# Edge stage of a graph network: the edge product one visit ahead, in two PSUM banks, with four places for the edge loads

**Profile.** How to read it: one execution, slowest core, us unless ns; L and a number is a source line. 1 busy time by engine, 2 the same in 40 slices (tenths; PEclk the granted TensorE clock), 3 DMA queues, 4 the chain that set the end, 5 groups by cost and what they waited for, 6 DMA issues and landing times. The chain is left out here.

```text
span 3234.7 us, 51863 instructions
## 1 busy us (share of the span) xinstructions
PE 2821.1 (87%) x13972; PEld 1940.0 (60%) x13973; DVE 2264.9 (70%) x4982; ACT 1419.5 (44%) x2839; POOL 79.4 (2%) x118
## 2 busy tenths in 40 slices
PE   4999999985999999688896979999977989878884
PEld 2544444442666666477784646676745777667673
DVE  5899999994223222789974447777758889588994
ACT  1455555552000100365552125666645566355552
POOL 0000010110000000000000001000000000000000
PEclk8999999997999999899998989999988999989997
DMA  2122333444333332433205521000033431333311
GB/s 69 51 91 91 112 122 120 130 150 147 120 113 128 121 111 94 150 113 117 90 26 171 170 68 20 0 0 0 0 107 106 127 110 50 124 116 110 99 50 40
DMA packets 195993, 302.02 MB, mean 93 GB/s; under 512 B 32997, under 2 KB 173332, under 8 KB 195892
## 3 DMA queue, kind: packets, MB, share of 16 engines
q1 hardware_dynamic: 184164, 254.31, 25.3%
q0 software_dynamic: 11728, 46.45, 4.0%
HBM read 252.71 MB, written 47.98 MB: 93 GB/s over the span
## 5 line engine op out<-in xcount | busy, mean ns | idle before, releaser
L1403 PE MATMUL ps<-h_att,t_p 125*125 125x257 f32 x3750 | 862.8, 389 | 93.5 <-DVE t_p L1357 63.4
L1403 PEld LDWEIGHTS ps<-h_att,t_p 125*125 125x125 f32 x3750 | 703.4, 191 | 245.4 <-DVE t_p L1357 105.3
L1261 ACT ACTIVATE t_e<-t_rrow,q 125x625 f32<-125x625 f32 x375 | 303.6, 810 | 282.7 <-DVE t_p L1357 279.7
L1357 DVE SCALAR_TENSOR_TENSOR t_p<-t_e,m_counts 125x625 f32<-125x625 f32 x375 | 299.1, 805 | 33.5 <-PE ps L1403 22.5
L1346 DVE TENSOR_TENSOR t_e<-t_e 125x1250 f32<-125x1250 f32 (+1 forms) x195 | 273.9, 1405 | 59.5 <-ACT t_e L1263 57.8
L829 PE MATMUL ps<-parts_a,a_ring 125*125 125x512 f16 x1250 | 281.1, 382 | 39.4 <-PEq L600 37.1
L1263 ACT ACTIVATE t_e<-t_rrow,q_slope 125x625 f32<-125x625 f32 x375 | 300.2, 801 | 0.0
L487 ACT ACTIVATE r_e<-ps 125x512 f32<-125x512 f32 x254 | 152.0, 598 | 325.7 <-PE ps L530 325.7
L425 DVE TENSOR_SCALAR marks<-t_iota,begin,key 125x1050 f16<-125x1050 uint16 x508 | 279.9, 551 | 0.1
L547 PE MATMUL ps<-r_e,dst_hot 125*42 125x257 f32 x1016 | 274.2, 392 | 0.0
L541 PE MATMUL ps<-marks,low_hot 125*128 125x504 f16 x1524 | 273.7, 314 | 0.0
(11 more groups left out here) (247 smaller groups left out, 4108.7 us busy)
## 6 DMA issues: line engine op xcount, KB each, us to landing
a_ring<-a_dram SPq DMA_DIRECT2D x100, 781.2 KB, 4.3
m_masks<-m_dram SPq DMA_DIRECT2D x75, 781.2 KB, 5.9
m_counts<-a_dram SPq DMA_DIRECT2D x75, 781.2 KB, 4.5
ea<-in_eaT SPq DMA_DIRECT2D x255, 125.0 KB, 2.1
a_dram<-a_out POOLq DMA_DIRECT2D x25, 781.2 KB, 3.9
m_dram<-m_out POOLq DMA_DIRECT2D x25, 781.2 KB, 3.9
gi_staged<-in_L_gnn_w SPq DMA_DIRECT2D x10, 512.0 KB, 5.9
xs<-in_x POOLq DMA_DIRECT2D x1, 3125.0 KB, 35.2
```

What stands on the lines that cost most here:

```text
L1261: act.activation(e[:, m, 0, c % 2, :], rrow[:, 0].rearrange("p j n -> p (j n)"), ACT.Exp, bias=k.q[:, c:c + 1])
L1357: dve.scalar_tensor_tensor(p[:, p_slot(g, c)], e[:, m, 0, c % 2, :].rearrange("p (j n) -> p j n", j=GB), 1.0, chunk(counts, c), ALU.min, A ...
L1403: mm = pe.matmul(k.ps[0:P, j, 0:D + 1], p[:, p_slot(g, c), j, :], k.h[:, c, :], start=(c == 0), stop=(c == NB - 1))
```

**Timings so far.**

| what | value |
|---|---|
| median of three runs | 3235.17 us |
| profiled execution, its own time | 3236.36 us |
| its span | 3234.7 us |
| TensorE busy, share of the span | 2821.1 us, 87% |
| VectorE busy | 2264.9 us, 70% |
| ScalarE busy | 1419.5 us, 44% |
| mean granted TensorE clock | 0.952 |
| first and last edge product (L529) | 62.4 us, 747.5 us |
| L467, f_hilo by ScalarE, mean | 404 ns |
| L395, mask by VectorE, 25 times, mean | 960 ns |
| L410 and L411, VectorE's share of emptying a window, 75 times, mean | 196 ns, 408 ns |

**Reference program.**

```python
# x: 3125 x 256; src, dst: 50000; edge_attr: 50000 x 64
e   = jax.nn.relu(ea @ ee_w1 + ee_b1) @ ee_w2 + ee_b2    # 64 -> 256 -> 256
msg = x[src] + e
agg = jax.ops.segment_sum(msg, dst, num_segments=n)
```

**Modification.** The tile ea gets four places instead of two, and the semaphores that free them start at 4 instead of 2. The edge product goes by turns into banks 6 and 7. TensorE makes the first visit's product ahead of the loops; from then on visit t makes the counts of t, the edge product of t + 1, and the sum of t. ScalarE makes the features of t + 1 ahead of the relu of t. VectorE makes the remainder f_hilo of t + 1, still between the marks of the first and of the second tile of t.

```diff
-        ea = sb("ea", [128, 2, 2 * P], F32)
+        ea = sb("ea", [128, 4, 2 * P], F32)
-        mlp = k.ps[0:P, 6, :].rearrange("p (i f) -> p i f", i=2)
+        def mlp(t):
+            return k.ps[0:P, bass.ds(t % 2 + 6, 1), :].rearrange("p a (i f) -> p (a i) f", i=2)
...
-                def low_features():
+                def low_features(ahead):
 
                     t = dve.snap(done)
-                    dve.wait_ge(s_fhi, t + 1)
+                    dve.wait_ge(s_fhi, t + (1 + ahead))
+                    t = t + ahead
...
                         marks_of(0)
-                        low_features()
+                        low_features(1)
                         marks_of(1)
...
-                def features():
+                def features(ahead):
 
                     t = act.snap(done)
-                    act.wait_ge(s_mlp, t + 1)
-                    act.wait_ge(s_ea, t * 16 + 32)
+                    act.wait_ge(s_mlp, t + (1 + ahead))
+                    act.wait_ge(s_ea, t * 16 + (32 + 16 * ahead))
+                    t = t + ahead
...
                     def visit(first):
+                        features(1)
                         t = act.snap(done)
                         act.wait_ge(s_acc, t + 1)
-                        act.wait_ge(s_mlp, t + 2)
-                        act.activation(r[:, :, 0:D], mlp[:], ACT.Relu).then_inc(s_r, 1)
+                        act.activation(r[:, :, 0:D], mlp(t), ACT.Relu).then_inc(s_r, 1)
                         act.reg_add(done, done, 1)
-                        features()
...
+                def edge_product(ahead):
+
+                    t = pe.snap(done)
+                    pe.wait_ge(s_fcopy, t + (5 + ahead))
+                    pe.wait_ge(s_flo, t + (5 + ahead))
+                    out = mlp(t + ahead)
+                    for i in range(2):
+                        pe.matmul(out[:, i], f_hilo[:, i, :], w_hi[:], start=True, stop=False, skip_group_check=True)
+                        mm = pe.matmul(out[:, i], f_low[:, i, :], w_low[0:B_LO + 1], start=False, stop=True,
+                                       skip_group_check=True)
+                    mm.then_inc(s_mlp, 1)
+
+                edge_product(0)
...
                     def visit(first):
                         t = pe.snap(done)
-                        pe.wait_ge(s_fcopy, t + 3)
-                        pe.wait_ge(s_flo, t + 3)
-                        for i in range(2):
-                            pe.matmul(mlp[:, i], f_hilo[:, i, :], w_hi[:], start=True, stop=False, skip_group_check=True)
-                            mm = pe.matmul(mlp[:, i], f_low[:, i, :], w_low[0:B_LO + 1], start=False, stop=True,
-                                           skip_group_check=True)
-                        mm.then_inc(s_mlp, 1)
...
                             mm.then_inc(s_used[i], 1)
+                        edge_product(1)
                         pe.wait_ge(s_hot, t + 1)
                         pe.wait_ge(s_r, t + 1)
```

More of the change, by code:

```diff
@@ L270, in slot_of @@
         def slot_of(tile, t):
-            return tile[:, bass.ds(t % 2, 1)].rearrange("p a (i e) -> p (a i) e", i=2)
+            return tile[:, bass.ds(t % 4, 1)].rearrange("p a (i e) -> p (a i) e", i=2)
         def dram(t, b):
@@ L324, in _ @@
                         sp.wait_ge(s_ea, t * 16 + 16)
-                        sp.dma_start(ea[:, bass.ds(t % 2, 1)].rearrange("p a e -> p (a e)"),
+                        sp.dma_start(ea[:, bass.ds(t % 4, 1)].rearrange("p a e -> p (a e)"),
                                      eaT[:, bass.ds(at_tile * P, 2 * P)]).then_inc(s_ea, 16)
@@ L332, in _ @@
                 sp.wait_ge(s_ea, t * 16 + 16)
-                sp.dma_start(ea[:, bass.ds(t % 2, 1)].rearrange("p a e -> p (a e)"), eaT[:, 0:2 * P]).then_inc(s_ea, 16)
+                sp.dma_start(ea[:, bass.ds(t % 4, 1)].rearrange("p a e -> p (a e)"), eaT[:, 0:2 * P]).then_inc(s_ea, 16)
                 sp.wait_ge(s_stored, 1)
@@ L446, in body @@
                     pairs(dve, regs, s, visit, after_first)
+                low_features(0)
                 sub_blocks(dve, body)
@@ L495, in body @@
                     pairs(act, regs, s, visit, after_first)
-                features()
+                features(0)
                 sub_blocks(act, body)
@@ L509, in _ @@
                 pe.sem_inc(s_ea, 16)
-                pe.sem_inc(s_flo, 2)
-                pe.sem_inc(s_fcopy, 2)
+                pe.sem_inc(s_flo, 4)
+                pe.sem_inc(s_fcopy, 4)
                 pe.sem_inc(s_free, 2)
```

**After the run.** Slower: a run takes 4.1% more time than it did.

| kernel | median | span of the profiled execution |
|---|---|---|
| before | 3235.32 us (4 runs) | 3234.7 us |
| after | 3367.49 us (4 runs) | 3366.7 us |

The change makes the kernel slower: the ratio is 1.0407, 95% interval 1.0395 to 1.0420, 132 us.

A forecast was written before the change was run, and what follows sets the result against it. A loop through the single f_hilo and the second tile's marks was to set 2.98 us a visit, some 0.4 more; over 254 visits about 100 us, less 20 at window starts: 80 us slower, 3313 us, 3270 to 3345 in 8 of 10.

The forecast's parts named there:

- hops: Edge stage, delays between engines: product until ScalarE may start 0.67 us, f_hilo to VectorE about 0.1 us.
- give-back: Window starts: idle VectorE hides the emptying, though not the 25 masks of 0.96 us; 20 us taken back.
- one loop opens: Edge stage, 2.54 us a visit: the product no longer waits for f_hilo of the same visit.
- the new loop: Edge stage: product, single f_hilo, remainder, second tile's marks, counts, next product; 2.98 us a visit, some 0.4 more than before.
- The hop from marks to counts: Edge stage, from VectorE's marks of the second tile to TensorE's counts: 0.14 us.
- the counts: Edge stage, TensorE: three of the six count matmuls ahead of the next product, about 0.50 us.
- some 0.4: Edge stage: extra us per visit, 2.98 against 2.54; over 254 visits about 100 us.
- The path to a faster kernel: Edge stage: VectorE never waits, its 2.35 us a visit is the limit; 50 us faster, 3185 us; chance of faster 0.08.
- Neither TensorE nor VectorE is full: Edge stage before the change: a loop through both engines, not either's own work, sets the 2.54 us visit.

**Why the prediction missed: the right loop, with its hops and its give-back too small.**

In what follows a visit is one pair of tiles of 125 edges in the edge stage, 254 in all; "product" is TensorE's edge product of a visit, "features" are the f16 inputs of that product, which ScalarE writes, and "remainder" is the part of them (f_hilo, line L404) that VectorE adds.

The prediction was that one loop opens (product, counts of the first tile, marks, remainder, next product, 2.54 us a visit) and a new one closes, through the single set of features and the marks of the second tile, and that the kernel is 80 us slower, 3313 us, at most 3345. (3235 and 80 are 3315; the 2 us change nothing.) It is 132 us slower, 3367.49 us. The direction and the new loop were right; the size of the loop was not.

**The main cause of the outcome.** The features of visit t + 1 overwrite the one set that the product of t reads; VectorE's remainder of those features stands ahead of the marks of the second tile, and the product of t + 1 in turn behind the counts that need those marks. That loop takes 3.22 us a visit where a visit took 2.54. It is shown from two sides. Moving the remainder behind the marks, by swapping two calls of VectorE and nothing else, brought 3367.49 to 3221.93 us, with 2.48 us in a plain visit. Giving the features two sets, with the order left alone, brought it to 3252.73 us. The loads of the edge features (ea), to which the profile puts down 222.6 us of ScalarE's waiting, were not touched in either, and the last of them was issued 12 us before its use.

**The step that failed: the hops.** The prediction added up the new loop to 2.98 us a visit; 3.22 was measured. Two of its terms, the hops from engine to engine, were too small. From the product's start until ScalarE may start it had 0.67 us, and 0.90 was measured; from f_hilo's end to VectorE's remainder it had an estimate of 0.1, and 0.22 was measured. The hop from marks to counts (0.14 forecast, 0.06 measured) and the counts (0.50, 0.47) were taken slightly too large. Together that is 0.24 us a visit, 61 us. The 0.67 was read from the relu of the kernel before, which carries its wait itself and whose PSUM address was fixed. The features read a place of ea that is chosen by a register, and in the compiled program ScalarE's instructions for them are, shortened,

```
L469 register work  [waits for the product, e_mlp]   # threshold of the next wait
L471 register work  [waits for the load, e_ea]       # address in ea
L471 ACTIVATE f_hilo<-ea 128x250
```

so that the waiting is done by register instructions, and threshold and address are worked out after the wait for the product. The views of lines L469 and L471 of the kernel after time the two, in ns (min/median/max):

```profile
L469 ACTq FUSED_REGOPS  x255: 37/42/48, 32.2 to 876.8; - x128
```

```profile
L471 ACTq FUSED_REGOPS  x255: 94/96/108, 35.5 to 876.9; - x128
```

The address work was in the kernel before too (86 to 94 ns), but there the features followed the relu, and VectorE waited for them in only 6 visits. With the address worked out ahead of the wait and the order of the work unchanged, the distance from product to features fell from 0.90 to 0.78 us, the hop to VectorE from 0.22 to 0.04, a visit to 2.90 us and the kernel to 3298.69 us. The relu shows the price of the address alone: in the kernel before with only the four places and the two banks added, its PSUM address comes from a register and it starts 0.82 us after the product instead of 0.67. The Trainium skill, Perfetto Trace Analysis, "Per-engine timelines", has for an instruction of VectorE or ScalarE that it is decoded and then waits in a queue, while an instruction of the sequencer alone waits in the sequencer itself, ahead of what follows it. By that rule the decode is hidden in the first case and exposed in the second, and these traces agree: 0.67 us to the waiting activation, 0.90 us where register work waits.

**The arithmetic.** 2.98 less 2.54 is 0.44 us; "some 0.4", times 254, was carried on as 100 us where 112 was due. That is 12 us more of the miss.

**The give-back.** At the 75 window starts VectorE also empties the window before, and in 25 of them makes a mask of 0.96 us. The prediction took back 20 us there, since VectorE would idle 0.5 us a visit (its own figures, 2.98 less 2.34, give 0.6) and hide the emptying but not the masks. The idle time is 1.01 us in a visit of the kernel after, so most of the masks is hidden as well (of the 1.03 us that such a start cost more than a plain visit, 0.34 is left), and 42 us came back. This error goes the other way, by 22 us. 80 + 61 + 12 - 22 is 131 us; that it meets the measured 132 so closely is in part luck, since single visits were read for all.

**The path to a faster kernel** was priced at 3185 us, for the case that the features come early enough for VectorE never to wait, with VectorE's own 2.35 us a visit as the limit. In this order they cannot: VectorE waits in nearly every visit (230 waits for f_hilo). With the remainder behind the marks the wait of VectorE shrinks to 0.26 us, but then TensorE is full at 2.48 us a visit, and the gain is 14 us (3221.93 against 3236.27 us of the kernel before, run beside it) and not 50. The figure of 2.35 us left out that TensorE needs 0.57 + 0.99 + 0.92 us for its own work. The prediction had started from "Neither TensorE nor VectorE is full"; of the 2.54 us of a visit before, TensorE had only 0.06 to give.

**The places and banks** (four places for ea, two PSUM banks for the product) were given no price by the prediction. Added alone to the kernel before, in its old order of work, they cost 34.7 us: in the old loop the product follows the remainder, and with its PSUM address worked out after the wait it starts 0.29 us after the remainder's end instead of 0.14. In the changed kernel this does not show: the remainder ends 1.28 us ahead of the product, which follows the counts at 0.47 us as forecast.

**What to carry to other kernels.**

Before taking a piece of work one step ahead, list for every buffer that it reads who writes it next, and follow that writer through the program order of each engine back to the piece itself: a loop that crosses three engines in fixed orders can become longer although every single wait has been moved earlier. If the buffer cannot be doubled, look first at the order of calls on the engine in the middle; here two swapped calls were worth 145.6 us. And ask of the engine that seems to have room what its own work takes from start to start: here TensorE's took 2.48 of 2.54 us, so inside a window moving the product ahead could win 0.06 us a visit and no more. When a hop is priced from another row, take one whose instruction has the same kind of address, fixed or by register, because the register work may stand between the semaphore and the instruction.

**What the runs showed of the hardware that was not expected.**

Register work between a wait and the instruction that it releases cost 0.12 to 0.18 us at each such place: ScalarE's features 0.90 against 0.78 us from the product's start, with a small copy of about 0.1 us still between; ScalarE's relu 0.82 against 0.67 us; VectorE's remainder 0.22 against 0.04 us from the end of the features; TensorE's product 0.29 against 0.14 us from the end of the remainder. The register instructions themselves show as 42 and 96 ns on ScalarE and 80 ns on TensorE's queue, and none of it appears as busy time. In the changed kernel a one-element copy from the same register-chosen place, ahead of the wait, left the address ready for the instruction after it.

Where two waits stand one after the other on an engine, the profile put the idle time of 151 of 254 visits down to the second, a load that was issued well ahead (the last one 12 us before its use): 222.6 us of waiting for the loads of ea, of which giving the features a second set, with the same loads, left 31.8.
